# Second products of a top-3 mixture: a written-out program on three engines put into rounds, and ten tiles worked on whole instead of seven

## The edit

`WHOLE` goes from 7 to 10, so 49 tiles are split and 10 run whole. The gathers of first halves rotate through 6 places, not 7, those of second halves through 4, not 5; places 5 and 6 take the whole tiles, as before. The order of the second part is now regular: 5 second halves, then ten times (4 second halves, 1 whole tile), then 4 second halves. TensorE, ScalarE and VectorE run it in hardware loops, with tile numbers, semaphore targets and addresses in registers; GpSimd's program stays written out. The weight diagonals, one of which ScalarE wrote after each GELU from a certain half on, are written among and behind the last halves, and TensorE waits for them group by group.

```diff
-WHOLE = 7
+WHOLE = 10
+PLACES = 6
+SINGLES = 4
+ROUNDS = WHOLE // 2
+OPEN = 5
...
-                    for i in range(FIRST):
-                        order.append(("second", i))
-                        if (i + 1) * WHOLE // FIRST > i * WHOLE // FIRST:
-                            order.append(("whole", FIRST + (i + 1) * WHOLE // FIRST - 1))
+                    order += [("second", i) for i in range(OPEN)]
+                    for w in range(WHOLE):
+                        order += [("second", OPEN + SINGLES * w + i) for i in range(SINGLES)] + [("whole", FIRST + w)]
+                    order += [("second", i) for i in range(OPEN + SINGLES * WHOLE, FIRST)]
...
-                            seats = (i % (DEEP if kind == "first" else QUAD + 1),)
+                            seats = (i % (PLACES if kind == "first" else SINGLES),)
...
# TensorE
-                                e = pe.value_load(owner[0:1, 1, u.tile:u.tile + 1], min_val=0, max_val=E1 - 1)
+                                e = pe.value_load(owner[0:1, 1, bass.ds(tile, 1)], min_val=0, max_val=E1 - 1)
...
+                            def first_round(j):
+                                for k in range(PLACES):
+                                    m = PLACES * j + k
+                                    turn_hidden(m + 1, (k + 1) % 2, (k + 1) % PLACES, j + 1 + (k + 1) // PLACES)
+                                    if isinstance(m, int) and m < 2:
+                                        pe.wait_ge(b_done, TT)
+                                    else:
+                                        pe.wait_ge(ya_ready, m - 1)
+                                    contract(m, k % 2, m, 0, k % 2)
...
-                            turn_hidden(0)
-                            for m in range(TILES):
-                                if m + 1 < TILES:
-                                    turn_hidden(m + 1)
-                                contract(m)
-                            pe.wait_ge(diag_ready, TT // 2 * TOP)
+                            turn_hidden(0, 0, 0, 1)
+                            first_round(0)
+                            with pe.Fori(1, FIRST // PLACES) as j:
+                                first_round(j)
+                            m = FIRST - 1
+                            turn_hidden(FIRST, FIRST % 2, 0, second_use(0, 0))
+                            pe.wait_ge(ya_ready, m - 1)
+                            contract(m, m % 2, m, 0, m % 2)
+                            for i in range(OPEN):
+                                second_alone(i, FIRST + i, FIRST + i)
+                            with pe.Fori(0, ROUNDS) as j:
+                                second_round(j)
+                            for i in range(OPEN + SINGLES * WHOLE, FIRST):
+                                second_alone(i, TILES - FIRST + i, len(turns) - FIRST + i)
...
# VectorE
                             dve.wait_ge(ya_ready, FIRST)
+                            dve.sem_inc(yo_ready, 2)
+                            for i in range(OPEN):
+                                second_out(FIRST + i, i, (FIRST + i) % 2)
+                            with dve.Fori(0, ROUNDS) as j:
...
```

More of the change, by code:

```diff
@@ L1718, in top3_mixture @@
                 turns = turns_of_products()
-                halves_of = [(n, c) for n, u in enumerate(turns) for c in ((0, 1) if u.kind == "whole" else (int(u.kind == "second"),))]
-                TILES = len(halves_of)
+                TILES = 2 * LT
+                used_by_first = [len([i for i in range(FIRST) if i % PLACES == a]) for a in range(DEEP)]
                 def landed(n, slot, ring):
@@ L1970, in scatter @@
                                 i = turns[n].tile
-                                pool.wait_ge(yo_ready, n - FIRST + 1)
+                                pool.wait_ge(yo_ready, n - FIRST + 3)
                                 pool.indirect_dma_start(p2_rows, bass.IndirectOffsetOnAxis(ap=dest[:, i:i + 1], axis=0),
@@ L2048, in bias, with turn_hidden @@
                                           start=True, stop=True).then_inc(b_mm, 1)
[L2050 to L2053, removed]
+                            def turn_hidden(m, side, seat, use, part=0):
+                                pe.wait_ge(hg_ld[seat], 16 * use)
                                 wait(pe, hT_ready, m - 1)
@@ L2055, in turn_hidden, with contract @@
                                 for k in range(KQ):
-                                    mm = pe.transpose(psV[:, m % 2, k * P:(k + 1) * P],
-                                                      hg[u.seat + m - u.half][:, k * P:(k + 1) * P], ident[:, :])
+                                    mm = pe.transpose(psV[:, side, k * P:(k + 1) * P],
+                                                      hg[seat + part][:, k * P:(k + 1) * P], ident[:, :])
                                 mm.then_inc(hT_mm, 1)
[L2060 to L2063, removed]
-                                e = pe.value_load(owner[0:1, 1, u.tile:u.tile + 1], min_val=0, max_val=E1 - 1)
+                            def contract(m, side, tile, c, y, opens=True, closes=True):
+                                e = pe.value_load(owner[0:1, 1, bass.ds(tile, 1)], min_val=0, max_val=E1 - 1)
@@ L2065, in contract @@
                                 pe.wait_ge(w2_ld[c], e * 16 + 16)
                                 pe.wait_ge(hT_ready, m + 1)
[L2067 to L2071, removed]
                                 for k in range(KQ):
-                                    mm = pe.matmul(psY[:, n % 2, 0:D], hT[:, m % 2, k, :], W2[c][:, e, k, :],
-                                                   start=k == 0 and not (whole and c == 1),
-                                                   stop=k == KQ - 1 and not (whole and c == 0))
+                                    mm = pe.matmul(psY[:, y, 0:D], hT[:, side, k, :], W2[c][:, e, k, :],
+                                                   start=k == 0 and opens, stop=k == KQ - 1 and closes)
@@ new lines, in second_use, with second_round @@
+                            def second_use(i, seat):
+                                return used_by_first[seat] + 1 + i
+                            def second_round(j):
+                                m = FIRST + OPEN + 12 * j
+                                halves = []
+                                for w in range(2):
+                                    for i in range(OPEN, OPEN + SINGLES):
+                                        halves.append((SINGLES * (2 * j + w) + i, 1, i % SINGLES,
+                                                       second_use(2 * j + w + i // SINGLES, i % SINGLES), 0, True, True))
+                                    t, use = FIRST + 2 * j + w, used_by_first[QUAD + 1] + 1 + 2 * j + w
+                                    halves.append((t, 0, QUAD + 1, use, 0, True, False))
+                                    halves.append((t, 1, QUAD + 1, use, 1, False, True))
+                                q = 0
+                                for h, (tile, c, seat, use, part, opens, closes) in enumerate(halves):
+                                    if h + 1 < len(halves):
+                                        _, _, seat1, use1, part1, _, _ = halves[h + 1]
+                                    else:
+                                        seat1, use1, part1 = OPEN % SINGLES, second_use(2 * j + 2 + OPEN // SINGLES, OPEN % SINGLES), 0
+                                    turn_hidden(m + h + 1, (FIRST + OPEN + h + 1) % 2, seat1, use1, part1)
+                                    if opens:
+                                        pe.wait_ge(yo_ready, OPEN + 10 * j + q + 1)
+                                    contract(m + h, (FIRST + OPEN + h) % 2, tile, c, (FIRST + OPEN + q) % 2, opens, closes)
+                                    q += closes
@@ L2078, in _, with second_alone @@
+                            def second_alone(i, m, n):
+                                if i + 1 < FIRST:
+                                    turn_hidden(m + 1, (m + 1) % 2, (i + 1) % SINGLES,
+                                                second_use((i + 1) // SINGLES, (i + 1) % SINGLES))
+                                pe.wait_ge(yo_ready, n - FIRST + 1)
+                                contract(m, m % 2, i, 1, n % 2)
                             pe.wait_ge(w1_ld[0], 16 * E1)
@@ L2097, in _ @@
                                 bias(i)
-                            turn_hidden(0)
-                            for m in range(TILES):
-                                if m + 1 < TILES:
-                                    turn_hidden(m + 1)
-                                contract(m)
-                            pe.wait_ge(diag_ready, TT // 2 * TOP)
+                            turn_hidden(0, 0, 0, 1)
[12 more added lines that the diff above has]
+                                second_alone(i, TILES - FIRST + i, len(turns) - FIRST + i)
                             for i in range(1, TT, 2):
                                 n = i // 2
```

(56 more changed lines are left out.)

## The computation

```python
def _apply_mixture(x, dw, W):
    y = jnp.zeros((x.shape[0], W.shape[1]), x.dtype)
    for e in range(W.shape[0]):
        y = y + x @ W[e].T * dw[:, e:e + 1]
    return y
h = _apply_mixture(x_flat, dw1, W1)      # 256 -> 1024
h = jax.nn.gelu(h, approximate=False)
y = _apply_mixture(h, dw2, W2)           # 1024 -> 256
y = y + dw3 @ b2
```

## Baseline

| what | value |
|---|---|
| time, median of 3 (range) | 1162.84 us (1162.39 to 1164.95) |
| the profiled execution's own time | 1161.97 us |
| its span | 1160.1 us |
| TensorE busy in the span | 1076.9 us (93%) |
| GpSimd busy in the span | 381.5 us (33%) |
| transposes of hidden halves start | about 848 us |
| last contraction ends | about 1128 us |

### Profiler output for the unedited kernel

The page is one execution under the profiler, slowest core; times in us unless marked ns, Lnnn a source line. Parts: engine busy times, 40 slices in busy tenths (PEclk is TensorE's granted clock), DMA queues, the critical chain, the costliest instruction groups (busy, mean ns, idle before and its releaser), DMA issues.

```text
span 1160.1 us, 19174 instructions
## 1 busy us (share of the span) xinstructions
PE 1076.9 (93%) x6013; PEld 803.6 (69%) x6013; DVE 553.7 (48%) x1137; ACT 424.7 (37%) x832; POOL 381.5 (33%) x421
## 2 busy tenths in 40 slices
PE   7999999998999999999839999999988889999984
PEld 4888744788998887888724454444477768888873
DVE  4988757766444445677687250143322221111114
ACT  1566644332112222665324443333333334223320
POOL 1221100000211002010115443455077776777760
PEclk8999999999999999999959999999989999999998
DMA  7000050001993005800205557899979987655548
GB/s 218 2 1 0 1 180 1 1 1 60 312 346 121 1 0 208 289 0 1 80 15 186 196 191 208 281 365 353 318 230 313 313 301 249 215 162 165 172 133 290
DMA packets 97506, 187.89 MB, mean 162 GB/s; under 512 B 14109, under 2 KB 40719, under 8 KB 97436
## 3 DMA queue, kind: packets, MB, share of 16 engines
q1 hardware_dynamic: 69442, 109.45, 27.1%
q0 software_dynamic: 23696, 73.69, 20.6%
q10 hardware_dynamic: 4298, 3.81, 1.0%
HBM read 133.56 MB, written 55.44 MB: 163 GB/s over the span
## 4 chain that ended last, share of the span: by engine, by line
PE 32%; DMA 8%; POOL 5%; DVE 3%; issue 2%; SPq 1%; ACT 0%; POOLq 0%; DVEq 0%; ACTq 0%
PE f_psH L2030 15%; PE f_psY L2073 12%; PE f_psV L2056 3%; POOL W L1684 2%; DMA W<-in_f_W1T 2%; DMA shared<-h_d,f_half_toks 2%; POOL shared L1684 2%; DMA p_d<-shared 1%; SPq L2327 1%; PE f_psT L2018 1%; DMA W<-p_d 1%; DMA sel<-h_d,f_toks 1%; DVE W L1648 1%; DMA sel<-h_d,f_half_toks 1%; DVE W L1643 0%
## 5 line engine op out<-in xcount | busy, mean ns | idle before, releaser
L2073 PE MATMUL f_psY<-W,a_W 128*128 x944 | 228.1, 385 | 7.6 <-issue 4.3
L2030 PE MATMUL f_psH<-W,f_xTk 128*128 x472 | 214.5, 595 | 5.3 <-ACT shared L2125 3.4
L2073 PEld LDWEIGHTS f_psY<-W,a_W 128*128 128x128 f32 x944 | 171.9, 192 | 31.4 <-issue 12.2
L2030 PEld LDWEIGHTS f_psH<-W,f_xTk 128*128 128x128 f32 x472 | 84.5, 190 | 94.0 <-issue 93.4
L2125 ACT ACTIVATE shared<-f_psH 128x512 f32<-128x512 f32 x118 | 70.5, 598 | 141.0 <-PE f_psH L2030 119.3
L1684 POOL DMA_INDIRECT W<-p_d,f_rows x96 | 95.2, 992 | 62.7 <-issue 24.4
L2130 ACT ACTIVATE a_W<-f_psV 128x512 f32<-128x512 f32 x118 | 70.5, 597 | 117.8 <-PE f_psV L2056 115.7
L1684 POOL DMA_INDIRECT shared<-h_d,f_half_toks x90 | 88.0, 977 | 59.2 <-DMA p_d<-shared 26.6
L2230 DVE TENSOR_SCALAR a_W<-W,f_wt 128x512 f32<-128x512 f32 x32 | 16.0, 500 | 187.7 <-DMA W<-p_d,f_rows 143.3
L1684 POOL DMA_INDIRECT a_W<-xn_d,f_toks x59 | 57.6, 976 | 91.0 <-PE f_psT L2018 55.5
L1510 POOL DMA_DIRECT2D m_eos<-m_eo x32 | 16.8, 525 | 199.5 <-DVE m_eo L1407 198.2
(11 more groups left out here) (296 smaller groups left out, 1835.3 us busy)
## 6 DMA issues: line engine op xcount, KB each, us to landing
p_d<-shared SPq DMA_DIRECT2D x118, 256.0 KB, 4.0
W<-in_f_W1T SPq DMA_DIRECT2D x24, 512.0 KB, 9.5
W<-in_f_W2T SPq DMA_DIRECT2D x24, 512.0 KB, 6.1
m_wg<-in_m_Wg SPq DMA_DIRECT2D x16, 512.0 KB, 4.1
m_wu<-in_m_Wu SPq DMA_DIRECT2D x16, 512.0 KB, 5.5
m_wd<-in_m_Wd SPq DMA_DIRECT2D x16, 512.0 KB, 6.2
h_d<-a_W SPq DMA_DIRECT2D x32, 256.0 KB, 5.0
W<-p_d SPq DMA_DIRECT2D x16, 384.0 KB, 9.3
```

What stands on the lines that cost most here:

```text
L2030: mm = pe.matmul(psH[:, n % 2, :], xTk[:, i, k, :], W1[c][:, e, k, :], start=k == 0, stop=k == KD - 1)
L2073: mm = pe.matmul(psY[:, n % 2, 0:D], hT[:, m % 2, k, :], W2[c][:, e, k, :], start=k == 0 and not (whole and c == 1), stop=k == KQ - 1 and ...
```

## Measured

About level: a run takes 0.46% more time than it did.

The changed kernel took 1169.76 us (median of 20 runs, 1162.69 to 1174.88), the kernel before 1164.29 us beside it (20 runs, 1162.22 to 1166.69). The ratio is 1.0046, 95% interval 1.0034 to 1.0057: slower by 5.5 us. The profiled execution took 1170.25 us, its span is 1168.4 us. That of before (1161.97 us) was one of its faster runs, so the two spans differ by 8.3 us, more than the medians.

The account below looks back on a forecast made before the run. GpSimd was taken to bound the stretch up to about 950 us, TensorE from then on. Terms of +3, +3, about -2 and +0.5 us summed to +4.5 us, giving 1167 us, range 1159 to 1176.

Parts of the forecast that it names:

- the collision of places at the seam: At the seam, second half 0 waits for the last first half's place; its 4.5 us fetch is partly hidden: +3 us.
- Fewer first halves under the same sums: Up to about 950 us, 41 halves, not 44, share 48 gathers; the last starved half comes later: +3 us.
- The late backlog of GpSimd: Late in the stage, TensorE regains what it loses to whole-tile fetches that GpSimd issues too late: about -2 us.
- Loops, registers and diagonals: Loops, register arithmetic and the diagonals together cost +0.5 us, the diagonals being off the path.
- The feared 0.1 us a half: The other risk: register work before each contraction costs 0.1 us a half, which would give 1175 us.
- The strongest way to a faster kernel: GpSimd's late backlog is worth more than seen, places are free in time, ending near 1159 us; faster given 0.20.

## Looking back

### Why the prediction was right

The forecast was 1167 us, slower, by a sum of four terms (+3, +3, -2 and +0.5 us); measured were 1169.76 us beside 1164.29 us, 5.5 us slower. Direction and main cause held. The sizes of all four terms were off, in both directions, and it was luck that they nearly cancelled.

**The main cause, the collision of places at the seam.** The change gathers the first halves into six places (buffers) in turn and leaves 49 of them. The last sits in place 0 (48 mod 6), and the first gather of the second part wants place 0 as well, so it cannot start until TensorE has transposed that last half. The prediction gave this +3 us: a fetch of 4.5 us, 1.73 us of it hidden by a contraction. The mechanism was right: GpSimd stood idle for 8.48 us, the fetch took 4.54 us, TensorE waited 3.63 us. The size was not. From half 48 (the last first half) to half 54, counted in TensorE's order from 0, TensorE took 20.5 us in place of 13.0; with the places of the second halves turned by one, so that the first one needs no busy place, it took 14.3 us. The collision itself thus cost 6.2 us, twice the term. The term left out 0.70 us between the last transpose and GpSimd's issue, and above all what comes behind the wait: TensorE was granted 1.2 GHz (0.50) up to 984.70 us, and one half with its eight matmuls and the next transposes took 4.5 us in place of 2.17. Two kernels show that this is the cause, from either side. With the places turned by one and all else as changed, the kernel took 1163.17 us, 6.6 us less. The kernel before, with nothing altered but that its first second half must wait for the last first half's place, took 1169.27 us beside 1163.93 us, a ratio of 1.0044, that of the whole change being 1.0046.

**Fewer first halves under the same sums, +3 us.** The step was that GpSimd, at 1.25 us an operation, gives 48 gathers of sums to 41 halves, not 44, so each of the halves up to the last one that TensorE waits for comes 0.10 us later. (That last one, with the fetch that ends at 949.5 us, is half 39 and not 36, which makes the term 3.5 us.) It is there, but smaller: from half 2 to half 48 the two kernels with seven whole tiles took 119.3 and 120.2 us, the four with ten took 120.6 to 122.4 us, about 1.9 us more on average, with one profile of each. The changed kernel's own profile has only 0.4 us of it. Kernels with the same number of whole tiles differ by as much as 1.8 us here, so the term is not measured well.

**The late backlog of GpSimd, -2 us.** GpSimd needs 2.57 us for the gather and scatter of a turn. Before, TensorE took 2.17 us for most turns and 2.42 us on average over the second part (66 halves in 59 turns), so that GpSimd fell behind and the fetches of whole tiles came late. Now five turns of a round hold six halves, 2.60 us a turn (the 2.53 us of the prediction is the average over the whole second part), and GpSimd keeps up. From half 54 to the last, the kernel before took 141.1 us, the changed one 136.4 us, which is 63 halves without one wait. So the term was 4.6 us, more than twice the estimate. In the kernel before the waits that the profile lists for TensorE between 1020 and 1127 us add up to 2.4 us only, but its halves came 4.3 us late over that stretch: behind each late fetch the start of the next contraction is exposed too, by 0.45 to 0.5 us, and gaps too short for the list add to it.

**Loops, registers and diagonals, +0.5 us.** In the long stretches loops cost nothing: TensorE was busy 132.00 of 132 us between 992 and 1124 us, through rounds with a tile number loaded from memory for every half. The feared 0.1 us a half (1175 us) did not come. At the seam, however, the register version has one wait more, 1.3 us (14.3 in place of 13.0 us with the places turned by one): it counts the first output of the second part as free only when ScalarE has copied out the last first half, and in both kernels with loops the contraction starts 1.07 us after that copy ends. The kernels written out have no such wait. That it belongs to the register form is argued from the code and the traces; no run took it away. The change written out, without loops, took 1167.72 us, ratio 1.0037 (1.0021 to 1.0054), within the interval of the changed kernel.

No term covers what lies behind the last contraction. It took 31.7 us before and 34.2 us after; in the other kernel with loops it was 33.1 us, in the other three without 31.9 to 32.3 us. Waiting for the diagonals is not the reason, as the prediction had it: the last was written at 1136.6 us and the first of the sums that use them began at 1142.1 us. The last of these sums took 2.88 us in place of 1.53, after 2.28 us in which TensorE stood idle. Why this end is longer stays open; these are single profiles.

Summed by the two profiles: +0.4 + 6.2 + 1.3 - 4.6 = +3.3 us in the stage, and +2.5 us behind it, beside +5.5 us measured. With the average of 1.9 us for the first part the stage gives +4.8 us.

**The strongest way to a faster kernel** was that the backlog is worth more and the places are free in time, ending near 1159 us. Its first half came true. Its second half was made true by an experiment, the turned places, and the kernel then took 1163.17 us, ratio 0.9988 (0.9973 to 1.0003): not clear of no change. Ten whole tiles alone, in the kernel before, gave 1163.95 us, ratio 1.0004. As far as single profiles show, what the late part gives back (3.2 and 4.6 us) is taken in good part by the starved first part (2.2 and 1.9 us), since each tile moved to "whole" takes a half out of the time in which GpSimd is the limit anyway; in the kernel with loops the wait of 1.3 us at the seam and 1.4 us behind the last contraction come on top.

### What to carry to other kernels

Where a rotation of buffers ends and another begins, work out by hand which buffer the last turn of the old one and the first of the new one take: one such collision (48 mod 6 = 0, the place that comes first in the new rotation) was worth 5.3 us when it was the only thing changed, while the rounds themselves cost nothing in the trace. When semaphore counts are made regular for a loop, look at the first turn: a count that was merged there appears to have cost 1.3 us. A wait on a fetch that cannot be hidden should be priced with what follows it, the half-clock matmuls and the exposed first instructions, which here added 2.2 to 2.6 us to waits of 2.3 to 3.8 us. And a gain at the end of a stage has to be held against the part at its start that the same count of tiles makes longer.

### What the runs showed of the hardware

A single idle spell of TensorE cost 2.2 to 2.6 us more behind it: in the changed kernel a wait of 3.6 us became 6.2 us of delay (against the same kernel with the places turned), in the kernel before with its seam held 3.75 us became 6.0 us, in the written-out form 2.3 us became 4.8 us, each time with the next eight matmuls at 3.4 to 3.8 us in place of 1.9. Shorter spells could do the same: in the kernel before, eight matmuls took 3.43 us behind a wait of 1.33 us (912.98 us), but 1.99 us behind one of 1.98 us (949.50 us), so in these rows the length of the last wait alone does not tell which clock follows. In the looped form a backward branch on TensorE was not to be seen in the matmul stream. The Trainium skill ("Advanced Engine Details and Errata", Sequencer and Instruction Queues) gives about 108 ns for a compare-and-branch; no row here shows the branch itself, only that it was hidden.
